# A Mamba and mixture-of-experts layer on one core: the first conv and u in halves, a moved norm, another order of the last sums and of the third output

## The chip, the cores and the metric

The kernel runs on one core of one Trainium2 chip. The metric is the device time of one execution in microseconds. The profile is that of one execution; its span goes from the first to the last instruction of the core.

## The reference

The input x has 4 sequences of 512 tokens and 128 channels, float32. With xn, the layer norm of x, the reference computes x + s * silu(f):

```python
# s: a selective scan (Mamba) over xn
h = layer_norm(xn) * ln_g + ln_b
x, z, dt_raw, res, Bm, Cm, sg = split(h @ in_proj_w.T)  # 4 x 128, 3 x 16
xc = silu(causal_conv(x, width 4) + conv_b);  dt = softplus(dt_raw)
hstate = exp(dt * A) * hstate + dt * Bm * xc            # 128 x 16 states
y = sum(hstate * Cm, states) + xc * D
s_seq = mean(hstate * sigmoid(sg), channels)
y = group_norm(y, 8 groups) * silu(z)
s = concat(y, s_seq) @ out_proj_w.T + res + xn
# f: 16 experts, the best two gated, and two shared ones, over xn
f = xn + sum(gate_e * (xn @ Wr_e + br_e)) + shared(xn)
```

## The kernel before

Channels lie on the 128 partitions, tokens along the free dimension, one sequence being 512 columns. A sequence has 128 channels x 16 states, which are spread as 8 *pairs* of [128, 512] tiles: a pair holds 16 channels x 8 states on the partitions, and k = 0, 1 are the lower and the upper eight states. There are 32 pairs in all (P = 8 b + p). For each pair

- the SP queue spreads 16 rows of dt and of u (= dt * xc) over the partitions (`spread_dt`, `spread_u`, 256 KB each), four buffers ahead;
- ScalarE computes the decays exp(dt * A) into PSUM (`decay`, two of 128x512, `da_rdy`);
- GpSimd multiplies u with the lower B rows and VectorE with the upper ones (`input_product`, tile `db`);
- VectorE runs two scans of 512 steps (`scan`, tile `hs`, `scan_done`);
- GpSimd multiplies the states with the C rows (`outputs`, 128x1024, tile `hc`, `hc_rdy`);
- TensorE sums `hc` into y (`sum_pairs`, bank `y_ps`) and `hs` into the state mean (`pair_mean`, bank `s_ps`). These matmuls have 32 columns of weights, and matmuls of different column groups overlap.

Between these, in the order written out by hand in each engine's `sequence(b, before, after)`, run the projections, norm, conv and router of the next sequence (n = b + 1), the group norm and output projection of the one before (b - 1), and the experts of the current one: a pair of experts needs gate rows spread by the SP queue (`g_bc`, 512 KB), a product on VectorE (`gated`, tile `xg`) and matmuls. Every engine and the SP queue run in program order, and each wait is on a semaphore, so a waiting instruction holds all those behind it.

**Start.** Ahead of pair 0, the first sequence's norm, dt projection, conv (`conv(0, da_ps)`: four taps into one bank), softplus, and the sigmoid of the conv (`conv_out`, `conv_log`, `conv_sigmoid`: Exp, Ln, Exp of 512 columns on ScalarE, tile `sx_t`) are done. VectorE makes xc (L537) and uv (L540), TensorE and ScalarE spread u of pair 0 (L1285 and `first_u`), VectorE makes `first_products` and the first scan. Statistics (`ln_stats`, L331 and L335), rstd (`ln_rstd(1, B - 1)` on ScalarE) and shifts (`shifts(1, B - 1)`, L344) of sequences 1 to 3 are computed at once in this start. ScalarE's `ln1(1)` (L593) normalizes sequence 1 behind the first gate rows, and the exp of the state gate and the decay of pair 1 follow it.

**End.** In the last sequence VectorE adds xn to the third sequence's projection (`plus_u(b - 1)`, L466) ahead of the scan of pair 31; GpSimd multiplies it with the gate (`times_g`), adds x into `o3` (`plus_x`), and SP stores it. Behind that, on GpSimd, come silu(f) of the last sequence (`f_silu`, tile `gf`) and its products with xn and x in halves (`gfx_rdy`, `rest_rdy`). TensorE's last steps are the mean of pair 30, `first_of_last_sums` (pairs 28 to 30), `last_sum` (pair 31; k = 0 from GpSimd, k = 1 from VectorE) and the mean of pair 31, then the output projection in halves in two banks. VectorE turns y into its group norm (L426 to L454), multiplies with silu(z) (L561), and for each half multiplies with `gf` (L566) and adds the rest (L569).

All engine calls of ScalarE go through the helper `go` (L574), all products of GpSimd through `tt` (L895); rows of the profile name these lines, and the tiles tell them apart.

## Time and profile before

| | us |
|---|---|
| median of 2 runs | 189.02 (187.0 to 191.04) |
| the profiled execution | 189.35 |
| its span | 187.6 |
| TensorE busy in the span | 164.7 (88%) |
| VectorE | 161.9 (86%) |
| GpSimd | 153.2 (82%) |
| ScalarE | 123.1 (66%) |
| granted TensorE clock, mean | 0.989 |

The profiled execution lasts 1.75 us longer than its span. PE is TensorE's matmuls, DVE VectorE, ACT ScalarE, POOL GpSimd, SP the queue that issues transfers. A timeline row has the start, the time from there to the end of the last of its xN merged instructions, engine, line, operation, out<-in with shape, and in brackets the idle time before it with what ended it. Matmuls of float32 take two passes and so stand as two records.

### The profile page before, as it was taken

How to read it: one execution, taken by the hardware profiler on the slowest of the kernel's cores; microseconds unless marked ns; L12 is line 12 of the kernel's file. 1: busy time of each engine (PE TensorE's matmuls, PEld its weight loads, DVE VectorE, ACT ScalarE, POOL GpSimd, SP SyncE). 2: the span in 40 equal slices, each digit the busy share in tenths (PEclk: the TensorE clock that was granted, in tenths of full speed). 3: DMA queues.
4: the chain of work that ended last, by engine and by line, in shares of the span. 5: the costliest groups of instructions: out<-in, count | busy, mean ns of one | idle time of the engine just before them, and what ended most of it. 6: DMA issues, size and time to landing. Idle time of an engine off the chain costs nothing. (4 is left out here: it accounts for less than half of the span.)

```text
span 187.6 us, 2607 instructions
## 1 busy us (share of the span) xinstructions
PE 164.7 (88%) x660; PEld 68.8 (37%) x660; DVE 161.9 (86%) x291; ACT 123.1 (66%) x228; POOL 153.2 (82%) x114
## 2 busy tenths in 40 slices
PE   7999889969957999969997999789969985999992
PEld 5753563322412534422342444232412332433351
DVE  3487979698979869999999699999998979998673
ACT  3769795887598566958796759768726362455410
POOL 1031499899995776999999999999999999686890
PEclk9999999999996999999999999999999999999999
DMA  5888959985999999967999999979999999910011
GB/s 156 248 303 202 247 154 304 289 257 126 277 325 264 308 248 253 250 174 166 260 293 285 284 247 242 247 206 261 296 270 318 253 257 311 325 54 2 2 56 56
DMA packets 20335, 42.55 MB, mean 227 GB/s; under 512 B 2352, under 2 KB 5056, under 8 KB 20192
## 3 DMA queue, kind: packets, MB, share of 16 engines
q1 hardware_dynamic: 20000, 42.05, 82.9%
q10 hardware_dynamic: 320, 0.33, 0.7%
q8 instruction: 5, 0.08, 0.2%
q14 instruction: 10, 0.08, 0.1%
HBM read 24.48 MB, written 1.38 MB: 138 GB/s over the span
## 5 line engine op out<-in xcount | busy, mean ns | idle before, releaser
L407 DVE TENSOR_TENSOR_SCAN hs<-da_ps,db 128x512 f32<-128x512 f32 x64 | 74.7, 1208 | 5.0 <-ACT da_ps L574 4.1
L895 POOL TENSOR_TENSOR hc<-hs,c_row 128x1024 f32<-128x1024 f32 (+1 forms) x32 | 74.6, 2333 | 4.3 <-DVE hs L407 3.5
L1113 PE MATMUL f_ps<-xg,wr 128*128 128x512 f32 x128 | 63.4, 622 | 15.0 <-DVE xg L418 15.0
L574 ACT ACTIVATE da_ps<-dt_sp,a_neg 128x512 f32<-128x512 f32 x64 | 42.5, 684 | 18.6 <-DVE hs L407 14.2
L895 POOL TENSOR_TENSOR db<-u_sp,b_row 128x512 f32<-128x512 f32 x31 | 39.4, 1277 | 8.5 <-DMA u_sp<-uv 5.9
L418 DVE TENSOR_TENSOR xg<-g_bc,xn_ps 128x1024 f32<-128x1024 f32 x32 | 38.4, 1202 | 5.8 <-DMA g_bc<-gates 5.7
L1113 PEld LDWEIGHTS f_ps<-xg,wr 128*128 128x128 f32 x128 | 23.1, 193 | 52.7 <-DVE xg L418 30.8
L389 DVE TENSOR_TENSOR db<-u_sp,b_ps 128x512 f32<-128x512 f32 x31 | 21.1, 679 | 0.0
L1122 PE MATMUL s_ps<-hs,cst 128*32 128x512 f32 x128 | 18.9, 604 | 0.0
L1143 PE MATMUL y_ps<-hc,cst 128*32 128x512 f32 x124 | 15.4, 595 | 0.0
L1082 PE MATMUL s_ps<-hpad,wx 128*128 128x512 f32 x24 | 11.1, 605 | 0.0
L1061 PE MATMUL work<-hpad,wrest 128*128 128x512 f32 x18 | 9.5, 610 | 0.0
L895 POOL TENSOR_TENSOR wsum<-ws 128x128 f32<-128x128 f32 x1 | 0.5, 456 | 10.8 <-DMA ws<-in_w_s 10.8
L574 ACT ACTIVATE gr<-y_ps,gve 128x1 f32<-128x1 f32 x4 | 1.0, 261 | 12.1 <-PE y_ps L1174 12.1
L1262 PE MATMUL s_ps<-warm 128*128 128x256 bf16 x36 | 6.7, 369 | 1.1 <-POOL warm L1020 1.1
L1143 PEld LDWEIGHTS y_ps<-hc,cst 128*32 128x32 f32 x124 | 4.0, 109 | 8.6 <-issue 7.1
L593 ACT ACTIVATE xn_tok<-x_tok,nm,r 128x128 f32<-128x128 f32 x16 | 6.6, 480 | 0.7 <-ACT g_rows L574 0.5
L1082 PEld LDWEIGHTS s_ps<-hpad,wx 128*128 128x128 f32 x24 | 4.3, 189 | 6.6 <-issue 5.8
L331 DVE BATCH_NORM_STATS2 st<-x_tok 128x6 f32<-128x128 f32 x16 | 3.5, 280 | 3.7 <-DMA x_tok<-in_x 3.7
L1122 PEld LDWEIGHTS s_ps<-hs,cst 128*32 128x32 f32 x128 | 3.0, 108 | 8.6 <-issue 7.0
L895 POOL TENSOR_TENSOR o<-o,x_ch 128x512 f32<-128x512 f32 (+1 forms) x5 | 5.7, 1154 | 0.1
L1262 PEld LDWEIGHTS s_ps<-warm 128*128 128x128 bf16 x36 | 4.7, 132 | 2.7 <-POOL warm L1020 1.1
(172 smaller groups left out, 237.6 us busy)
## 6 DMA issues: line engine op xcount, KB each, us to landing
g_bc<-gates SPq DMA_DIRECT2D x32, 512.0 KB, 8.1
dt_sp<-dtv SPq DMA_DIRECT2D x32, 256.0 KB, 8.3
u_sp<-uv SPq DMA_DIRECT2D x31, 256.0 KB, 8.9
c_row<-bc SPq DMA_DIRECT2D x6, 256.0 KB, 8.6
x_tok<-in_x SPq DMA_DIRECT2D x4, 256.0 KB, 6.1
wr<-in_w_r SPq DMA_DIRECT2D x1, 1024.0 KB, 8.5
x_ch<-in_xT SPq DMA_DIRECT2D x4, 256.0 KB, 8.4
b_row<-bc SPq DMA_DIRECT2D x3, 256.0 KB, 5.8
```

What stands on the lines that cost most here:

```text
L389: inc(dve.tensor_tensor(db[:, P % DBR, 1, :], u_sp[:, P % RING, :], b_ps[:, :], ALU.mult), "db_second")
L407: inc(dve.tensor_tensor_scan(hs[:, P % RING, k, :], da_ps[:, k * L:(k + 1) * L], db[:, P % DBR, k, :], 0.0, ALU.mult, ALU.add), "scan_done")
L418: inc(dve.tensor_tensor(xg[:, G % XG, :, :], g_bc[:, G % GR, :, :], xn_ps[:, :].unsqueeze(1).to_broadcast([128, 2, L]), ALU.mult), "xg_rdy")
L574: act.activation(dst, src, func, **kw).then_inc(S[name], 1)
L593: ins = act.activation(dst[:, t, :], x_tok[:, k, :], ACT.Identity, scale=r[:, k:k + 1], bias=nm[:, k:k + 1])
L895: pool.tensor_tensor(dst, a, b, op).then_inc(S[name], 1)
L1061: pe.matmul(ps[:, :], w, hpad[:, hcols(n)], start=True, stop=True).then_inc(S[done], 1)
L1082: mm = pe.matmul(ps[:, 0:L], wx[:, k, :], hpad[:, n % KEEP * XP + k:n % KEEP * XP + k + L], start=(k == 0), stop=(k == KW - 1))
L1113: mm = pe.matmul(f_ps[:, :], wr[:, e, :], xg[:, G % XG, k, :], start=False, stop=(e == E - 1))
L1122: mm = pe.matmul(s_ps[copy, :], sel_s[:, k, :], hs[:, P % RING, k, :], start=(q == 0), stop=(q == NQ - 1))
L1143: mm = pe.matmul(y_ps[32 * j:32 * j + 32, :], sel_y[:, w, :], hc[:, P % HCR, k, :], start=(w == 0 and k == 0), stop=(w == 1 and k == 1))
L1262: pe.matmul(ps[:, 0:L // 2], warm[:, 0:128], warm[:, :], start=True, stop=True)
```

## The change

- The first conv is computed in two column halves, in the two halves of `da_ps`, each half with its own signal. Its sigmoid (now `first_sigmoid`), xc, uv (now VectorE's `first_u`), the spread of u by TensorE and its copy (ScalarE's `first_u`) are in halves too, and the second half of the spread goes to the bank `work`, so `gate_rows(0)` waits for both copies.
- ScalarE's order in the start: both sigmoid halves, B rows, router exp, decay of pair 0, u, then rstd of sequences 1 and 2. Their shifts stand behind the first scan on VectorE, and with them the statistics of sequence 3, whose rstd follows `h_out` in pair 1 and whose shifts follow the scan of pair 3.
- In the last sequence VectorE's `plus_u(b - 1)` moves from ahead of the scan of pair 31 to behind the last product, and TensorE's `out_proj(b - 1)` from pair 28 to pair 27.
- TensorE's mean of pair 30 moves behind the last sum.
- GpSimd computes the last sequence's gate and rest first, into `zl` and `sf_t`, and then the third sequence's output, in place in `o1`, from where SP stores it. The last halves no longer wait for that store.

```diff
@@ -86,6 +86,10 @@
         sel_y = cst[:, C_Y:C_Y + 2 * 32].rearrange("p (w m) -> p w m", w=2)
         sel_s = cst[:, C_S:C_S + 2 * 32].rearrange("p (k m) -> p k m", k=2)
         sel_u = cst[:, C_U:C_U + 128]
+
+        def norms(n):
+
+            return (1, 2, 2, 3)[n]
 
         def v(i, n=1):
             return vecs[:, i:i + n]
...
@@ -308,9 +312,10 @@
                     store(b - 2)
                 if p == 5:
                     residual(b)
-            store(B - 2)
+            eng.wait_ge(S["third_rdy"], 1)
+            eng.dma_start(out[:, cols(B - 2)], o1[:, :]).then_inc(S["out_done"], 16)
             for k, half in enumerate(HALVES):
-                eng.wait_ge(S["o3_rdy"], B + k)
+                eng.wait_ge(S["o3_rdy"], B - 1 + k)
                 eng.dma_start(out[:, (B - 1) * L:][:, half], o3[:, half]).then_inc(S["out_done"], 16)
             eng.wait_ge(S["out_done"], 16 * (B + 1))
...
@@ -390,11 +395,20 @@
 
             def first_products():
 
-                dve.wait_ge(S["u0_rdy"], 1)
+                dve.wait_ge(S["u0_rdy"], 2)
                 dve.wait_ge(S["b_row_rdy"], 1)
                 inc(dve.tensor_tensor(db[:, 0, 0, :], u_sp[:, 0, :], b_row[:, 0:L], ALU.mult), "db_first")
                 dve.wait_ge(S["pe_b1"], 1)
                 inc(dve.tensor_tensor(db[:, 0, 1, :], u_sp[:, 0, :], b_ps[:, :], ALU.mult), "db_second")
+
+            def first_u(k, x_done, u_done):
+
+                half = HALVES[k]
+                dve.wait_ge(S["first_sx"], 3 * k + 3)
+                inc(dve.scalar_tensor_tensor(xc[:, half], da_ps[:, k * L:k * L + L // 2], v(V_CB), sx_t[:, half], ALU.add, ALU.mult),
+                    x_done)
+                dve.wait_ge(S[x_done], 1)
+                inc(dve.tensor_tensor(uv[:, half], dtv[:, half], xc[:, half], ALU.mult), u_done)
 
             def scan(P):
@@ -478,6 +492,11 @@
                 for p in range(NP):
                     P = b * NP + p
                     scan(P)
+                    if P == 0:
+                        shifts(1, 2)
+                        ln_stats(3)
+                    if P == 3:
+                        shifts(3, 3)
                     for G in expert_pairs(b, p):
                         gated(G)
                     if P + 1 < PAIRS:
@@ -504,10 +523,11 @@
                             top_eight(n)
                             top_two(n)
                             without_top_two(n)
-                    if p == (7 if after else 6) and before:
+                    if p == 7 and before and after:
                         plus_u(b - 1)
                 if not after:
                     last_outputs()
+                    plus_u(b - 1)
 
             ln_stats(0)
             dve.wait_ge(S["vec_in"], 16)
@@ -530,17 +550,13 @@
             dve.wait_ge(S["sp_pos"], 1)
             dve.wait_ge(S["sp_ln"], 1)
             inc(dve.tensor_tensor(dtv[:, 0:L], spp[:, :], sp[:, :], ALU.add), "dtv_rdy")
-            ln_stats(3)
+            dve.wait_ge(S["dtv_rdy"], 1)
+            first_u(0, "first_xc", "first_uv")
             biased_scores(0)
             score_max(0)
-            dve.wait_ge(S["sx_rdy"], 1)
-            inc(dve.scalar_tensor_tensor(xc[:, 0:L], da_ps[:, 0:L], v(V_CB), sx_t[:, :], ALU.add, ALU.mult), "xc_rdy")
-            dve.wait_ge(S["dtv_rdy"], 1)
-            dve.wait_ge(S["xc_rdy"], 1)
-            inc(dve.tensor_tensor(uv[:, 0:L], dtv[:, 0:L], xc[:, 0:L], ALU.mult), "uv_rdy")
+            first_u(1, "xc_rdy", "uv_rdy")
             exp_sum(0)
             sum_inverse(0)
-            shifts(1, B - 1)
             top_eight(0)
             top_two(0)
             without_top_two(0)
@@ -560,13 +576,13 @@
             dve.wait_ge(S["pe_out"], b)
             inc(dve.scalar_tensor_tensor(yn[:, :], yv[:, :], gc[:, :], zs[:, slot(b)], ALU.subtract, ALU.mult), "yz_rdy")
             dve.wait_ge(S["gf_rdy"], b + 1)
-            dve.wait_ge(S["out_done"], 16 * b)
+            dve.wait_ge(S["out_done"], 16 * (b - 1))
             for k, (ps, half) in enumerate(zip(LAST_BANKS, HALVES)):
                 dve.wait_ge(S["pe_out"], b + 1 + k)
-                inc(dve.tensor_tensor(o3[:, half], ps[:, half], gf[:, half], ALU.mult), "o2_rdy")
-                dve.wait_ge(S["o2_rdy"], b + 1 + k)
+                inc(dve.tensor_tensor(o3[:, half], ps[:, half], zl[:, half], ALU.mult), "last_o2")
+                dve.wait_ge(S["last_o2"], 1 + k)
                 dve.wait_ge(S["rest_rdy"], 1 + k)
-                inc(dve.tensor_tensor(o3[:, half], o3[:, half], o1[:, half], ALU.add), "o3_rdy")
+                inc(dve.tensor_tensor(o3[:, half], o3[:, half], sf_t[:, half], ALU.add), "o3_rdy")
 
         @block.scalar
         def _(act):
...
@@ -646,21 +662,26 @@
                 log1p(n, "sp_exp", "sp_ln", sp[:, :])
 
             def conv_out(n):
-
-                act.wait_ge(S["pe_conv"], n + 1)
-                act.wait_ge(S["ncb_rdy"], 1)
-                if n > 0:
-                    act.wait_ge(S["xc_rdy"], n)
-                bank = s_ps if n else da_ps
-                go("sx_e", sx_t[:, :], bank[:, 0:L], ACT.Exp, scale=-1.0, bias=ncb[:, :])
-                if n > 0:
-                    go("cv_rdy", cv[:, :], bank[:, 0:L], ACT.Identity, bias=v(V_CB))
+                act.wait_ge(S["pe_conv"], n)
+                act.wait_ge(S["xc_rdy"], n)
+                go("sx_e", sx_t[:, :], s_ps[:, 0:L], ACT.Exp, scale=-1.0, bias=ncb[:, :])
+                go("cv_rdy", cv[:, :], s_ps[:, 0:L], ACT.Identity, bias=v(V_CB))
+
+            def first_sigmoid(k):
+
+                half = HALVES[k]
+                act.wait_ge(S["first_conv"], 1 + k)
+                go("first_sx", sx_t[:, half], da_ps[:, k * L:k * L + L // 2], ACT.Exp, scale=-1.0, bias=ncb[:, :])
+                act.wait_ge(S["first_sx"], 3 * k + 1)
+                go("first_sx", sx_t[:, half], sx_t[:, half], ACT.Ln, bias=one_t[:, :])
+                act.wait_ge(S["first_sx"], 3 * k + 2)
+                go("first_sx", sx_t[:, half], sx_t[:, half], ACT.Exp, scale=-1.0)
 
             def conv_log(n):
-                log1p(n, "sx_e", "sx_l", sx_t[:, :])
+                log1p(n - 1, "sx_e", "sx_l", sx_t[:, :])
 
             def conv_sigmoid(n):
-                neg_exp(n, "sx_l", "sx_rdy", sx_t[:, :], sx_t[:, :])
+                neg_exp(n - 1, "sx_l", "sx_rdy", sx_t[:, :], sx_t[:, :])
 
             def z_out(n):
                 act.wait_ge(S["pe_z"], n + 1)
@@ -709,8 +730,9 @@
                     go("c_row_rdy", c_row[:, 0, k, :], bank[:, :], ACT.Copy)
 
             def first_u():
-                act.wait_ge(S["pe_u0"], 1)
-                go("u0_rdy", u_sp[:, 0, :], s_ps[:, :], ACT.Copy)
+                for k, (bank, half) in enumerate(zip((s_ps, work), HALVES)):
+                    act.wait_ge(S["pe_u0"], 1 + k)
+                    go("u0_rdy", u_sp[:, 0, half], bank[:, half], ACT.Copy)
 
             def second_half_b(n):
@@ -829,6 +851,8 @@
                             experts_exp(b - 1)
                     if p == 1 and after:
                         h_out(n)
+                        if not before:
+                            ln_rstd(3, 3)
                     if p == 1 and before:
                         experts_sigmoid(b - 1)
                     if p == 2 and after:
@@ -870,14 +894,14 @@
             xn_out(0)
             softplus_sides(0)
             softplus_log(0)
-            conv_out(0)
-            conv_log(0)
-            conv_sigmoid(0)
+            act.wait_ge(S["ncb_rdy"], 1)
+            for k in range(2):
+                first_sigmoid(k)
+            first_rows()
             rt_exp(0)
-            first_rows()
-            ln_rstd(1, B - 1)
             decay(0)
             first_u()
+            ln_rstd(1, 2)
             first_c()
             gates_out(0)
             gates_to_dram(0)
@@ -939,7 +963,7 @@
                 tt("dtv_rdy", dtv[:, slot(n)], spp[:, :], sp[:, :], ALU.add)
 
             def x_silu(n):
-                pool.wait_ge(S["sx_rdy"], n + 1)
+                pool.wait_ge(S["sx_rdy"], n)
                 pool.wait_ge(S["cv_rdy"], n)
                 if n > 1:
                     pool.wait_ge(S["yv_rdy"], n - 1)
@@ -1037,17 +1061,23 @@
             P = PAIRS - 1
             pool.wait_ge(S["scan_done"], 2 * P + 1)
             tt("last_hc_pool", hc[:, P % HCR, 0, :], hs[:, P % RING, 0, :], c_row[:, b % 2, 0, :], ALU.mult)
-            times_g(b - 1)
-            plus_x(b - 1)
-            f_silu(b)
+
+            pool.wait_ge(S["sf_rdy"], b + 1)
+            pool.wait_ge(S["zs_rdy"], B)
+            tt("gf_rdy", zl[:, :], fv[:, :], sf_t[:, :], ALU.mult)
             pool.wait_ge(S["gf_rdy"], b + 1)
-            pool.wait_ge(S["o3_rdy"], b)
             pool.wait_ge(S["xch_in1"], 32)
             for half in HALVES:
-                tt("gfx_rdy", o1[:, half], xn_ch[:, b % KEEP * L:][:, half], gf[:, half], ALU.mult)
+                tt("gfx_rdy", sf_t[:, half], xn_ch[:, b % KEEP * L:][:, half], zl[:, half], ALU.mult)
             for k, half in enumerate(HALVES):
                 pool.wait_ge(S["gfx_rdy"], 1 + k)
-                tt("rest_rdy", o1[:, half], o1[:, half], x_ch[:, (b % 2) * L:][:, half], ALU.add)
+                tt("rest_rdy", sf_t[:, half], sf_t[:, half], x_ch[:, (b % 2) * L:][:, half], ALU.add)
+
+            times_g(b - 1)
+            pool.wait_ge(S["o2_rdy"], b)
+            pool.wait_ge(S["xch_in0"], 32)
+            pool.wait_ge(S["out_done"], 16 * (b - 1))
+            tt("third_rdy", o1[:, :], o1[:, :], x_ch[:, slot(b - 1)], ALU.add)
 
         @block.tensor
         def _(pe):
@@ -1076,6 +1106,13 @@
                 pe.wait_ge(S["sv_rdy"], n - 1) if n > 1 else pe.wait_ge(S["rt_sc"], 1)
                 flip(n, xh_tok, "xh_tok_rdy", "pe_h", s_ps)
 
+            def first_conv():
+                for i, half in enumerate(HALVES):
+                    for k in range(KW):
+                        mm = pe.matmul(da_ps[:, i * L:i * L + L // 2], wx[:, k, :], hpad[:, half.start + k:half.stop + k], start=(k == 0),
+                                       stop=(k == KW - 1))
+                    mm.then_inc(S["first_conv"], 1)
+
             def conv(n, ps):
                 pe.wait_ge(S["h_rdy"], n + 1)
                 for k in range(KW):
@@ -1129,7 +1166,7 @@
                     if b > 0:
                         pe.wait_ge(S["sv_rdy"], b)
                     if b < B - 1:
-                        pe.wait_ge(S["sx_e"], b + 2)
+                        pe.wait_ge(S["sx_e"], b + 1)
                         pe.wait_ge(S["cv_rdy"], b + 1)
                 for r in range(2):
                     mm = pair_mean(b, q, r)
@@ -1216,8 +1253,6 @@
                         state_mean(b, 0)
                     if p == 4 and not after:
                         state_mean(b, 1)
-                        pe.wait_ge(S["zl_rdy"], B)
-                        out_proj(b - 1)
                     if p == 5:
                         if after:
                             state_mean(b, 1)
@@ -1240,6 +1275,9 @@
                             pe.wait_ge(S["sp_pos"], n + 1)
                             pe.wait_ge(S["sp_abs"], n + 1)
                             project(n, rest_of(W_SG), "pe_sg", work)
+                    if p == 3 and not after:
+                        pe.wait_ge(S["zl_rdy"], B)
+                        out_proj(b - 1)
                     if p == 1 and not after:
                         pe.wait_ge(S["o1_rdy"], b - 1)
                         project(b, rest_of(W_Z), "pe_z", work)
@@ -1271,7 +1309,7 @@
             pe.wait_ge(S["h_rdy"], 1)
             project(0, whead[:, W_DT:W_DT + D], "pe_dt", y_ps)
             pe.wait_ge(S["wx_rdy"], 1)
-            conv(0, da_ps)
+            first_conv()
             pe.wait_ge(S["wrest_in"], 16)
             pe.wait_ge(S["xn_ch_rdy"], 1)
             scores(0, s_ps)
@@ -1281,10 +1319,13 @@
             pe.wait_ge(S["sp_abs"], 1)
             project(0, rest_of(W_C), "pe_c", y_ps)
             pe.wait_ge(S["rt_sc"], 1)
+            pe.wait_ge(S["first_uv"], 1)
+            pe.matmul(s_ps[:, HALVES[0]], sel_u, uv[:, HALVES[0]], start=True, stop=True).then_inc(S["pe_u0"], 1)
+            pe.wait_ge(S["b_row_rdy"], 1)
             pe.wait_ge(S["uv_rdy"], 1)
-            pe.matmul(s_ps[:, :], sel_u, uv[:, 0:L], start=True, stop=True).then_inc(S["pe_u0"], 1)
+            pe.matmul(work[:, HALVES[1]], sel_u, uv[:, HALVES[1]], start=True, stop=True).then_inc(S["pe_u0"], 1)
             project(0, rest_of(W_C + D), "pe_c", f_ps)
-            pe.wait_ge(S["b_row_rdy"], 1)
+            pe.wait_ge(S["u0_rdy"], 2)
             gate_rows(0)
             pe.wait_ge(S["c_row_rdy"], 1)
             keep_clock(8, y_ps)
@@ -1295,9 +1336,9 @@
                 sequence(b, b > 0, b < B - 1)
 
             b = B - 1
-            pair_mean(b, NQ - 1, 0)
             first_of_last_sums()
             last_sum()
+            pair_mean(b, NQ - 1, 0)
             pair_mean(b, NQ - 1, 1).then_inc(S["means_done"], 1)
             pe.wait_ge(S["o1_rdy"], b)
             pe.wait_ge(S["xg_rdy"], PAIRS)
```

## Rows read from the trace of the kernel before

**Rows 1.** Table by stretches: us, busy time by engine, TensorE clock, DMA share, GB/s

```profile
71.81:161.08 89.27, 79.08 (x299) 29.91 (x299) 84.66 (x129) 60.37 (x107) 89.00 (x61) 1.00 0.99 257
```

**Rows 2.** Timeline of GpSimd, where the long busy stretch begins

```profile
71.81 1.27 POOL L895 TENSOR_TENSOR db<-u_sp,b_row 128x512 f32<-128x512 f32 x1 [2.67 <-DMA u_sp<-uv]
```

**Rows 3.** DMA issues at 60 to 61 us: size and us to landing

```profile
u_sp<-uv SPq DMA_DIRECT2D x1, 256.0 KB, 11.2
```

**Rows 4.** Timeline of ScalarE, start

```profile
11.62 0.72 ACT L574 ACTIVATE sp<-sp,one_t 128x512 f32<-128x512 f32 x1
...
13.27 0.69 ACT L574 ACTIVATE sx_t<-da_ps,ncb 128x512 f32<-128x512 f32 x1 [0.93 <-PE da_ps L1082]
13.99 0.72 ACT L574 ACTIVATE sx_t<-sx_t,one_t 128x512 f32<-128x512 f32 x1
14.74 0.63 ACT L574 ACTIVATE sx_t<-sx_t 128x512 f32<-128x512 f32 x1
15.28 0.24 ACT L574 ACTIVATE se<-scm 128x64 f32<-128x64 f32 x1
...
18.24 0.60 ACT L574 ACTIVATE u_sp<-s_ps 128x512 f32<-128x512 f32 x1 [0.41 <-PE s_ps L1285]
...
21.71 1.65 ACT L593 ACTIVATE xn_tok<-x_tok,nm,r 128x128 f32<-128x128 f32 x4 [0.49 <-ACT g_rows L574]
...
23.74 1.29 ACT L574 ACTIVATE da_ps<-dt_sp,a_neg 128x512 f32<-128x512 f32 x2
```

**Rows 5.** Timeline of TensorE, start: the first conv

```profile
9.64 3.60 PE L1082 MATMUL da_ps<-hpad,wx 128*128 128x512 f32 x8
```

**Rows 6.** Timeline of VectorE, start

```profile
13.05 0.86 DVE L331 BATCH_NORM_STATS2 st<-x_tok 128x6 f32<-128x128 f32 x4
13.95 0.38 DVE L335 BATCH_NORM_AGGREGATE mv<-st 128x2 f32<-128x6 f32 x4
...
16.26 0.69 DVE L540 TENSOR_TENSOR uv<-dtv,xc 128x512 f32<-128x512 f32 x1
...
20.19 2.33 DVE L407 TENSOR_TENSOR_SCAN hs<-da_ps,db 128x512 f32<-128x512 f32 x2
...
24.45 2.34 DVE L407 TENSOR_TENSOR_SCAN hs<-da_ps,db 128x512 f32<-128x512 f32 x2 [1.35 <-ACT da_ps L574]
```

**Rows 7.** Timeline of VectorE, end

```profile
171.65 0.66 DVE L389 TENSOR_TENSOR db<-u_sp,b_ps 128x512 f32<-128x512 f32 x1
172.79 0.69 DVE L466 TENSOR_TENSOR o<-work,xn_ch 128x512 f32<-128x512 f32 x1 [0.47 <-PE work L1185]
173.40 2.33 DVE L407 TENSOR_TENSOR_SCAN hs<-da_ps,db 128x512 f32<-128x512 f32 x2
...
177.97 0.75 DVE L426 SCALAR_TENSOR_TENSOR yv<-xc,vecs,y_ps 128x512 f32<-128x512 f32 x1 [1.53 <-PE y_ps L1162]
...
180.58 1.23 DVE L561 SCALAR_TENSOR_TENSOR yn<-yv,gc,zs 128x512 f32<-128x512 f32 x1
183.51 0.42 DVE L566 TENSOR_TENSOR o<-work,gf 128x256 f32<-128x256 f32 x1 [1.70 <-PE work L1320]
```

**Rows 8.** Timeline of GpSimd, end

```profile
171.81 2.38 POOL L895 TENSOR_TENSOR hc<-hs,c_row 128x1024 f32<-128x1024 f32 x1 [1.58 <-DVE hs L407]
174.69 1.28 POOL L895 TENSOR_TENSOR hc<-hs,c_row 128x512 f32<-128x512 f32 x1 [0.50 <-DVE hs L407]
...
179.85 1.41 POOL L895 TENSOR_TENSOR o<-xn_ch,gf 128x256 f32<-128x256 f32 x2
```

**Rows 9.** Timeline of TensorE, the sums of the last sequence

```profile
174.26 2.05 PE L1143 MATMUL y_ps<-hc,cst 128*32 128x512 f32 x12
176.03 1.05 PE L1162 MATMUL y_ps<-hc,cst 128*32 128x512 f32 x2
```

**Rows 10.** DMA issues at 178 us and later: size and us to landing

```profile
out_ch<-o SPq DMA_DIRECT2D x1, 256.0 KB, 2.5
```

## What the change will do to the time

> **What bounds the kernel now.** I read the three-stretch table first, then the timelines of the start and of the end, then the waits. From 71.81 to 161.08 us GpSimd (POOL) is busy 89.00 of 89.27 us, and the DMA share is 0.99 [rows 1]: the middle of the kernel is paced by GpSimd, with VectorE (DVE) 84.66 busy and a full DMA system just behind it. GpSimd enters that stretch when a spread of u lands, after a wait of 2.67 us [rows 2]; that spread was issued in a stretch in which u took 11.2 us to land [rows 3]. So the reader should see three separate pieces: a start of some 70 us in which ScalarE (ACT), VectorE and the DMA queue hand work to each other, a middle that runs at GpSimd's pace whatever reaches it, and an end of 16 us which is a single chain. The change edits the first 34 us and the last 15 us.
>
> **The start, up to the first scan.** Before, ScalarE is done with softplus at 11.62 + 0.72 = 12.34, idles 0.93 for the first conv, then runs the three sigmoid steps 0.69, 0.72, 0.63, starting 13.27 and ending at 15.37 [rows 4]. The conv's passes start at 9.64 and end at 13.24 [rows 5]. In halves the same columns stream through, so the first half is ready near 9.64 + 1.8 = 11.45, ahead of 12.34: the 0.93 of idle goes. What it costs is six instructions in place of three. No ScalarE instruction of 256 columns is in the trace. A 64-column Exp took 0.24 against 0.63 for 512 columns [rows 4], a slope of 0.87 ns a column, so halving takes about 0.22 off: 0.47 + 0.50 + 0.41 = 1.38 a half. Bounds: half of the full price (1.02) and the full price (2.04). I take 1.38, since the row interpolates it. Six of them with gaps of 0.03 from 12.37 end near 15.27, only 0.1 before today's 15.37. But the first half is ready at 13.8, so VectorE does xc and uv of that half meanwhile. The half-width VectorE price is 0.42 [rows 7]. The second half then needs 0.42 + 0.1 + 0.42 after 15.3: uv complete at about 16.25 against 16.26 + 0.69 = 16.95 now [rows 6], 0.7 earlier. The scores and their maximum now stand behind the first half of uv, but they still end near 15.2, and the router's exp stands later on ScalarE than before, so that is hidden.
>
> Behind uv come the router's steps and then the two first products and the scan of pair 0, all in VectorE's order. The copy of u would otherwise be the limit: 18.24 + 0.60 [rows 4] becomes about 18.2, as the four small rstd steps have been moved behind it and each half of the copy is 0.38 (same slope). The scan of pair 0, now at 20.19 [rows 6], starts at about 19.55: a gain of 0.65.
>
> **The start, behind the first scan.** Here is a wait that the change adds. The shifts for sequences 1 and 2 used to be done before the first products. Now they stand behind scan(0) in VectorE's order. ScalarE's normalization of sequence 1 (x4, 1.65) waits for them; it started at 21.71 after a wait for its own gate rows [rows 4]. Scan(0) takes 2.33 and now ends at 19.55 + 2.33 = 21.88; with some 0.2 for the shift and its signal ScalarE starts at 22.1, 0.4 later than now. Queued behind it on ScalarE are the exp for the state gate and the decay of pair 1, today at 23.74, and scan(1) waits for that decay: 1.35 of idle before 24.45 [rows 4, 6]. So scan(1) moves from 24.45 to about 24.85. The statistics of sequence 3 (0.86 + 0.38) [rows 6] move from the idle time before the scores to this same place; together with two shifts and the product of pair 1 they end near 24.2, inside the wait for the decay, and cost nothing. If that cover were gone they would cost 1.2. The rstd steps of sequence 3 stand behind the copy of h in pair 1, four small instructions of about 0.25, before a decay that then waits for a scan anyway: hidden. Its two shifts behind scan(3) are 0.3 on VectorE, in front of a scan(4) for which ScalarE is late: hidden.
>
> **What of the start reaches the middle.** ScalarE and VectorE leave the start 0.4 late. The spreads of u and the gate rows for the DMA queue leave up to 0.6 early, since uv, the copy of u and so the gates are earlier. The stretch ends in a queue of transfers with landings of about 11 us [rows 3], and GpSimd waits for one of these, not for ScalarE [rows 2]. Bounds for this term: -0.6 if the transfers carry their lead through, +0.4 if each is released by the late scans. I take 0, between the two, as the releases alternate.
>
> **The end.** Today VectorE does the product of pair 31 (171.65 + 0.66 = 172.31), then waits 0.47 for the third sequence's projection and adds u (0.69) ahead of scan(31) at 173.40 [rows 7]. The add moves behind the last product. Scan(31) can start at 172.3 and ends at 174.65, 1.1 earlier. Not all of that arrives. GpSimd's last state product waits for its previous one, which runs 171.81 + 2.38 = 174.19 and hangs on scan(30) that hasn't moved; today it starts at 174.69 after 0.50 of idle for the scan [rows 8]. It starts at 174.15 and ends at 175.43 instead of 175.97. On TensorE the sums of pairs 28 to 30 start 174.26 in 12 passes and the last sum starts 176.03, when GpSimd's product arrives [rows 9]. The former take until about 175.6 to be issued. So the last sum can start at 175.6, 0.43 earlier, and with it the y sum at 177.97 [rows 7]. The gain is 0.45; bounds are 0 and 0.54. The mean of pair 30, moved behind the last sum, takes nothing from it: today it runs while TensorE waits for GpSimd's product at 174.19. Behind, it runs beside the mean of pair 31 in other column groups, before s is wanted 1.6 after y: 0. Moving the third sequence's projection to pair 27 changes only the order in a stretch where TensorE has work: 0.
>
> From the y sum to the end (177.97 to 187.60) the chain is VectorE's statistics, the group means, the matmuls, two multiplies and adds of 0.42 [rows 7] and the last store. All of it shifts by 0.45. GpSimd's work for the last sequence now comes first: from 175.7 (when ScalarE's last sigmoid is ready) one product of 1.28, two halves of 1.41 together [rows 8] and two more, ready near 179.8, while it is wanted at 183. Then the third sequence's two products: 179.8 + 2.5 = 182.3, and its store.
>
> **A port.** The multiply with two inputs in SBUF ahead of the last matmuls took 1.23, where the same kind of instruction with one input in PSUM took 0.75 [rows 7]; GpSimd was running from 179.85 [rows 8]. The price of that meeting, 0.48, is in today's span and I leave it in. The Trainium skill (SBUF — State Buffer, its introductory section on the two sides) says that a VectorE instruction with two SBUF inputs and a GpSimd instruction that reads SBUF hold a common port pair exclusively, the first for its whole length. By that rule the multiply, due at 180.15, waits for the third sequence's first product until about 181.05 and ends at 181.8, before its matmul at 182.3, so the sum would be the same; met by the second product it would be rival C.
>
> **Sum.** 189.35 (the profiled execution: span 187.60 plus 1.75 around it) + 0 (start) - 0.45 (end) = 188.9. That execution is 0.33 above the median of the runs shown, 189.02, and these lie between 187.0 and 191.04.
>
> **Forecast and rivals.**
> The forecast, with the start's loss and lead cancelling: 188.9, in its own terms 188.4 to 189.3. Chance 0.5.
> A: the late normalization is carried through. For it: ScalarE runs almost without a gap from 21.71 on, and scan(1) hangs on it. Against it: 89 us at GpSimd's pace in between. Time: 189.35 + 0.4 - 0.45 = 189.3. Chance 0.2.
> B: the transfers' lead wins. For it: the wait that opens the middle is for a transfer. Time: 189.35 - 0.6 - 0.45 = 188.3. Chance 0.12.
> C: the port. The multiply meets the second of GpSimd's late products (181.05 to 182.3) and then needs about 0.6: ready at 182.9 where 182.3 is wanted. It decides when VectorE arrives after 181.05 rather than at 180.15. Time: 189.35 - 0.45 + 0.6 = 189.5. Chance 0.05.
> D, on the slower side: the third sequence's store is now the last but two in the SP queue and is issued at 182.4 instead of 178.57; the kernel ends only when it has landed. It decides from a landing of over 4.8 us (end at 187.15). Quiet, that size took 2.5 [rows 10], which speaks against it. In the loaded stretch of the middle such transfers took 11.2 [rows 3]. With 6 us it would be in at 188.4: 190.1 or more. Chance 0.05.
> E: the middle locks in another way. Its waits for transfers (2.67 in one place alone [rows 2]) could be met or doubled by a shift of some tenths; that is worth up to 2 or more either way. Chance 0.08.
> That the change does nothing that can be measured is contained in all but E: none of the sizes exceeds 1.3 us.
>
> **Chances.** 2% is 3.8 us, about what a measurement of this kernel can tell from no change. No worked case reaches it; only E, with the unevenness of the runs themselves (4 us between the two shown), does. Faster by over 2%: 0.06; within 2%: 0.88; slower by over 2%: 0.06. Range: the cases lie between 188.3 and 190.1, and one median stands to another as unevenly as the runs do, so 187.1 to 190.6.
>
> **What would show it.** In the changed profile: the six half sigmoid steps of about 0.4 to 0.5 starting by 12.4; scan(0) near 19.55 and scan(1) near 24.85, with ScalarE idle before the normalization of sequence 1 and released by VectorE's shift; scan(31) directly behind the product of pair 31, GpSimd's last state product without a wait; the last sum some 0.45 nearer to the end of scan(30); the third sequence's store landed before the last half. The forecast is wrong if GpSimd's busy stretch begins over 0.5 away from 71.8, if the port wait before the last matmuls grows over 1 us, or if the kernel ends on the third sequence's store.

## The result: slower, by more than the worked cases allowed

The changed kernel took 191.16 us in the median of 27 executions (188.54 to 199.8), the kernel before 189.03 us in the median of 26 (186.83 to 196.26). The ratio is 1.0087, 95% interval 1.0051 to 1.0123. The prediction said 188.9, range 187.1 to 190.6: the time is outside, and the sign is the other one. The ratios here and below compare the least disturbed executions of each kernel, and so leave out the changed kernel's five with a mean granted clock under 0.96 (193.98 to 199.8 us, its five slowest), so the median of all executions and the mean granted clock stand beside them.

The profiled execution of the changed kernel is one of its fastest, 188.73 us (span 186.9), 0.62 under the profiled one of before. So the pair of traces alone would have told the opposite of the measurement. The traces show where things went; what they cost needs the many executions.

**The start.** Timeline of ScalarE, changed kernel, the rows that answer to [rows 4]:

```profile
12.30 0.46 ACT L590 ACTIVATE sx_t<-da_ps,ncb 128x256 f32<-128x256 f32 x1
12.79 0.51 ACT L590 ACTIVATE sx_t<-sx_t,one_t 128x256 f32<-128x256 f32 x1
13.33 0.42 ACT L590 ACTIVATE sx_t<-sx_t 128x256 f32<-128x256 f32 x1
...
14.68 0.42 ACT L590 ACTIVATE sx_t<-sx_t 128x256 f32<-128x256 f32 x1
...
17.88 0.37 ACT L590 ACTIVATE u_sp<-work 128x256 f32<-128x256 f32 x1
...
22.77 1.65 ACT L609 ACTIVATE xn_tok<-x_tok,nm,r 128x128 f32<-128x128 f32 x4 [2.25 <-DVE nm L349]
24.33 0.57 ACT L590 ACTIVATE sg_t<-work 128x512 f32<-128x512 f32 x1
24.81 1.28 ACT L590 ACTIVATE da_ps<-dt_sp,a_neg 128x512 f32<-128x512 f32 x2
```

The halves do what they were priced at: 0.46, 0.51 and 0.42 against 0.47, 0.50 and 0.41. But the normalization starts at 22.77, not 22.1. The timeline of VectorE, answering to [rows 6], shows why:

```profile
15.65 0.42 DVE L411 TENSOR_TENSOR uv<-dtv,xc 128x256 f32<-128x256 f32 x1
...
19.49 2.33 DVE L421 TENSOR_TENSOR_SCAN hs<-da_ps,db 128x512 f32<-128x512 f32 x2
21.74 1.08 DVE L349 SCALAR_TENSOR_TENSOR nm<-mv,r 128x8 f32<-128x8 f32 x2
22.74 0.86 DVE L336 BATCH_NORM_STATS2 st<-x_tok 128x6 f32<-128x128 f32 x4
...
25.51 2.34 DVE L421 TENSOR_TENSOR_SCAN hs<-da_ps,db 128x512 f32<-128x512 f32 x2 [0.92 <-ACT da_ps L590]
```

and the timeline of GpSimd over the same time:

```profile
21.45 2.69 POOL L919 TENSOR_TENSOR db<-u_sp,b_row 128x512 f32<-128x512 f32 x2 [2.29 <-DMA u_sp<-uv]
```

Scan(0) starts at 19.49 (19.55 was forecast). The two shifts of 8 columns take 1.08 together, one of them 1.03; in the kernel before the same two shifts, there of 12 columns, took 0.15 and 0.17. GpSimd's first product began at 21.45 and lasts 1.27, to 22.7. Until then VectorE does not get on; e6 below tests whether the product is the reason. So scan(1) moves by 1.06, from 24.45 to 25.51, not by 0.4.

TensorE pays for it too. Its transposes of sequence 1 need the tokens that ScalarE normalizes, and the bank `work`, which ScalarE's exp of the state gate (`sg_t`), queued behind the normalization, reads first. Timelines of TensorE, the changed kernel and the kernel before:

```profile
24.95 0.66 PE L1087 MATMUL work<-cst,xn_tok 128*128 128x128 f32 x4 [2.16 <-ACT sg_t L590]
```

```profile
23.89 0.66 PE L1057 MATMUL work<-cst,xn_tok 128*128 128x128 f32 x4 [0.40 <-ACT sg_t L574]
```

The wait grew from 0.40 to 2.16. This hole of 2.16 us is not in my prediction at all.

**The middle.** Table by stretches, changed kernel, and the row of GpSimd where its long stretch begins, to be held against [rows 1] and [rows 2]:

```profile
71.81:161.08 89.27, 80.52 (x300) 30.80 (x299) 83.62 (x129) 59.79 (x106) 86.47 (x59) 0.98 0.97 256
```

```profile
70.28 1.27 POOL L919 TENSOR_TENSOR db<-u_sp,b_row 128x512 f32<-128x512 f32 x1 [2.02 <-DMA u_sp<-uv]
```

In this execution GpSimd enters its busy stretch 1.5 earlier but is idle for 2.8 of it, where before it was idle for 0.27, so it does not set the pace throughout. Scan(28) begins at 160.12 in both kernels. One pair of traces cannot tell what the start is worth there: e1 below, whose start is that of the kernel before, has scan(28) at 157.94.

**The end.** Timelines of VectorE and GpSimd, answering to [rows 7] and [rows 8]:

```profile
172.21 2.33 DVE L421 TENSOR_TENSOR_SCAN hs<-da_ps,db 128x512 f32<-128x512 f32 x2
174.57 0.69 DVE L488 TENSOR_TENSOR hc<-hs,b_ps 128x512 f32<-128x512 f32 x1
175.18 0.69 DVE L480 TENSOR_TENSOR o<-work,xn_ch 128x512 f32<-128x512 f32 x1
177.40 0.75 DVE L440 SCALAR_TENSOR_TENSOR yv<-xc,vecs,y_ps 128x512 f32<-128x512 f32 x1 [1.54 <-PE y_ps L1199]
...
180.01 1.61 DVE L577 SCALAR_TENSOR_TENSOR yn<-yv,gc,zs 128x512 f32<-128x512 f32 x1
182.94 0.43 DVE L582 TENSOR_TENSOR o<-work,zl 128x256 f32<-128x256 f32 x1 [1.31 <-PE work L1361]
```

```profile
171.79 3.62 POOL L919 TENSOR_TENSOR hc<-hs,c_row 128x1024 f32<-128x1024 f32 x2 [1.57 <-DVE hs L421]
...
179.81 1.26 POOL L919 TENSOR_TENSOR o<-o,gf 128x512 f32<-128x512 f32 x1
181.15 1.60 POOL L919 TENSOR_TENSOR o<-o,x_ch 128x512 f32<-128x512 f32 x1
```

Scan(31) starts 1.19 earlier and GpSimd's last state product follows without a gap. The y sum comes at 177.40 against 177.97, 0.57 earlier, and the last multiplies keep that. The multiply ahead of the last matmuls waits out GpSimd's product (179.81 + 1.26 = 181.07) and takes 1.61 instead of 1.23; it ends at 181.62, its matmul runs at 182.20: harmless, as the prediction had it. The third sequence's store is issued at 182.78 and took 2.5 us to land, as in [rows 10].

### The profile page after: what moved, and what is told of

It reads as the page before. It is cut to its first block, busy times and chain, and to the rows that moved or that the text cites. A ratio compares the mean times of both kernels' runs of the same rounds, so it can differ in the third digit from the quotient of the medians.

```text
span 186.9 us, 2640 instructions
## 1 busy us (share of the span) xinstructions
PE 163.7 (88%) x670; PEld 70.0 (37%) x670; DVE 164.1 (88%) x295; ACT 124.1 (66%) x236; POOL 153.7 (82%) x114
## 4 chain that ended last, share of the span: by engine, by line
PE 36%; DVE 23%; ACT 13%; issue 12%; DMA 11%; ACTq 1%; POOL 1%; DVEq 1%
PE f_ps L1150 15%; DVE hs L421 8%; DVE xg L432 7%; DMA g_bc<-gates 4%; PE s_ps L1119 4%; DMA gates<-g_rows 4%; PE y_ps L1180 4%; ACT da_ps L590 4%; DVE db L394 2%; PE s_ps L1159 2%; ACT sp L590 2%; PE f_ps L1144 2%; DMA dt_sp<-dtv 2%; PE f_ps L1143 1%; DMA x_tok<-in_x 1%
## 5 line engine op out<-in xcount | busy, mean ns | idle before, releaser
L1150 PE MATMUL f_ps<-xg,wr 128*128 128x512 f32 x128 | 64.3, 632 | 13.2 <-DVE xg L432 13.2
L1300 PE MATMUL s_ps<-warm 128*128 128x256 bf16 x36 | 5.7, 328 | 1.1 <-POOL warm L1044 1.1
L590 ACT ACTIVATE zl<-work 128x512 f32<-128x512 f32 x4 | 2.4, 594 | 5.4 <-PE work L1091 5.4
L919 POOL TENSOR_TENSOR zs<-zl,sz_t 128x512 f32<-128x512 f32 x4 | 5.1, 1273 | 0.0
```

The lines of the kernel that those rows point to most:

```text
L590: act.activation(dst, src, func, **kw).then_inc(S[name], 1)
L919: pool.tensor_tensor(dst, a, b, op).then_inc(S[name], 1)
L1150: mm = pe.matmul(f_ps[:, :], wr[:, e, :], xg[:, G % XG, k, :], start=False, stop=(e == E - 1))
L1300: pe.matmul(ps[:, 0:L // 2], warm[:, 0:128], warm[:, :], start=True, stop=True)
```

## The experiments

What each showed, with its profiled execution's row for the start. The wait is TensorE's idle time before the transposes of sequence 1. The clock is the mean over the executions of the granted TensorE clock (1.00 is full speed), and the next column counts executions under 0.96; for the changed kernel both go over 28 executions, the median over 27. The kernel before, run beside the others, had medians of 190.43 (32 executions, clock 0.984), 190.04 (29, 0.986) and 190.28 (23, 0.981) in the three groups e1 to e4, e5 to e8 and e9 to e12, and none of these 84 under 0.96. Of its 26 executions beside the changed kernel no clock is on record.

| kernel | executions | median us | ratio (95%) | clock | under 0.96 | wait | scan(1) |
|---|---|---|---|---|---|---|---|
| changed | 27 | 191.16 | 1.0087 (1.0051, 1.0123) | 0.970 | 5 | 2.16 | 25.51 |
| e1 end alone | 12 | 188.08 | 0.9979 (0.9932, 1.0025) | 0.979 | 0 | 0.39 | 24.67 |
| e2 start alone | 9 | 192.18 | 1.0149 (1.0049, 1.0248) | 0.973 | 1 | 2.37 | 25.61 |
| e3 norm not moved | 12 | 188.93 | 0.9926 (0.9860, 0.9992) | 0.982 | 0 | 0.40 | 23.66 |
| e4 shifts before scan(0) | 12 | 186.9 | 0.9916 (0.9873, 0.9958) | 0.982 | 0 | 0.39 | 23.98 |
| e5 hole filled | 12 | 188.71 | 1.0046 (0.9995, 1.0097) | 0.984 | 0 | 0.63 | 25.69 |
| e6 GpSimd held | 12 | 189.07 | 0.9944 (0.9858, 1.0030) | 0.979 | 2 | 1.69 | 24.92 |
| e7 norm moved alone | 6 | 193.0 | 1.0219 (1.0140, 1.0298) | 0.971 | 2 | 2.24 | 26.44 |
| e8 norm in idle places | 12 | 188.53 | 1.0014 (0.9961, 1.0068) | 0.989 | 0 | 0.40 | 24.81 |
| e9 changed, again | 6 | 194.23 | none | 0.970 | 1 | 2.14 | 25.43 |
| e10 as e5, beside e9 | 12 | 189.08 | 1.0028 (0.9982, 1.0075) | 0.981 | 0 | 0.23 | 25.38 |
| e11 e7, hole filled | 6 | 190.78 | 1.0130 (1.0058, 1.0202) | 0.978 | 0 | 0.25 | 26.52 |
| e12 norm split | 12 | 188.41 | 0.9889 (0.9811, 0.9966) | 0.981 | 0 | 0.39 | 23.84 |

### Which part: e1 to e3

e1 is the kernel before with the edits of the end only: `plus_u` behind `last_outputs`, `out_proj` at pair 27, the mean of pair 30 behind the last sum, GpSimd's new order and `third_rdy`. e2 is the changed kernel with these undone.

> Only the edits of the end, on the start of the kernel before (the first conv, u and the norm as before). If the loss of the change lies in its start (theory S), this one is faster than the kernel before by the 0.5 to 0.6 us that the end of the profiled executions shows (ratio near 0.997), with the y sum near 177.4 if scan(28) stays at 160.1. If the loss lies in the end (theory E: the new order of the last sequence), it is slower, ratio near 1.008.

> Only the edits of the start, with the end of the kernel before. Theory S: slower by the whole loss of the change and the 0.6 us that the end gives: 1.6 + 0.6 us, ratio near 1.012, scan(1) near 25.5. Theory E: the same as before or faster, ratio 0.995 to 1.000.

e1: 0.9979, and e2: 1.0149. The end gives a little (its interval includes 1), and the loss lies in the start. Theory E falls. e3 splits the start; its edit of the changed kernel on VectorE (with rstd back ahead of the decay of pair 0 on ScalarE):

```diff
                     scan(P)
-                    if P == 0:
-                        shifts(1, 2)
-                        ln_stats(3)
-                    if P == 3:
-                        shifts(3, 3)
...
+            ln_stats(3)
             first_u(0, "first_xc", "first_uv")
...
             sum_inverse(0)
+            shifts(1, B - 1)
             top_eight(0)
```

> The changed kernel with the statistics, rstd steps and shifts of sequences 1 to 3 put back ahead of the first products, the halves and the new end kept. Theory S1 (within the start the moved norm is the cause): scan(1) at 24.0 or earlier instead of 25.5, and the ratio to the kernel before falls to about 0.995. Theory S2 (the halves are the cause, since they send the spreads of u and the gate rows earlier against the scans): the ratio stays near 1.009.

Scan(1) is at 23.66 and the ratio is 0.9926: with halves and new end but the norm where it was, the kernel is no slower than before, and by its ratio a little faster. Theory S1 holds, S2 falls.

### Where in the move: e4, e7 and e8

e4 puts only the first shifts elsewhere:

```diff
             first_products()
+            shifts(1, 2)
...
                     if P == 0:
-                        shifts(1, 2)
                         ln_stats(3)
```

> The changed kernel with the shifts of sequences 1 and 2 ahead of the first scan instead of behind it, all else kept. They no longer meet GpSimd's product of pair 1, which in the changed kernel runs from 21.45 to 22.7 while the second shift waits. Scan(0) 0.3 later (19.8), ScalarE's normalization of sequence 1 at about 20.95, behind its own transfer, instead of 22.77, scan(1) near 23.7. Theory S1: ratio to the kernel before 0.993 to 0.997. Theory S2: it stays near 1.009.

> The kernel before with nothing but the moved statistics, rstd steps and shifts. Theory S1: it carries the loss alone. Scan(0) ends at 22.5 and GpSimd's products of pairs 1 and 2 run from 22.2 to 24.8, so the shift waits for the first of them until 23.4 and the normalization starts near 23.5; scan(1) near 26.2, TensorE idle for nearly 3 us; ratio 1.012 to 1.02. If it needs the halves to do harm, the ratio is 1.000 to 1.005.

e4 gave 0.9916: one line moved across one scan, against the changed kernel's 1.0087. e7, the kernel before with only the move, gave 1.0219, the worst of all and somewhat over the 1.012 to 1.02 expected, so the move needs no halves to do harm. With them (e2, 1.0149) it may do less, since scan(0) ends earlier; the two intervals overlap. e4 still has shifts behind scan(3). Its timeline of VectorE:

```profile
33.52 3.05 DVE L349 SCALAR_TENSOR_TENSOR nm<-mv,r 128x4 f32<-128x4 f32 x2
```

and of GpSimd:

```profile
32.94 2.37 POOL L919 TENSOR_TENSOR hc<-hs,c_row 128x1024 f32<-128x1024 f32 x1
35.26 1.29 POOL L919 TENSOR_TENSOR db<-u_sp,b_row 128x512 f32<-128x512 f32 x1
```

Two operations on four columns took 3.05 us there, each until one of GpSimd's products was over. I had written 0.3 for them and called them hidden. e8 takes these away too:

> The changed kernel with the statistics of sequence 3 back before the scores, the rstd steps of sequences 1 to 3 together behind the copy of u, and all shifts between the first products and the first scan, where GpSimd is idle: no shift meets a product of GpSimd, neither behind scan(0) nor behind scan(3), where the two of sequence 3 took 1.1 us in the changed kernel and 3.05 in the kernel with only the first shifts moved. Scan(0) near 20.1, scan(1) near 23.8, scan(4) near 37. Ratio to the kernel before 0.988 to 0.994, no slower than the two kernels that undo one part of the move (0.9926, 0.9916).

It missed: 1.0014. Its raw statistics stood ahead of the first half of xc, and in the profiled execution scan(0) was at 20.73 rather than 20.1 and scan(1) at 24.81 rather than 23.8; scan(4) came at 38.09 rather than 37. By the median of all executions (188.53 against 190.04) it is faster than before, by the ratio it is not; I leave it as inconclusive.

### The port: e6

```diff
             best_gates(0)
+            pool.wait_ge(S["ln2_shift"], 2)
             input_product(1)
```

> The changed kernel in which GpSimd's product of pair 1 waits until VectorE has made the shifts of sequences 1 and 2. Theory P (the second shift, of 8 columns, waited for the port that this product held until 22.7): both shifts take 0.3 instead of 1.08, the normalization starts at 22.1 instead of 22.77 and scan(1) at 24.85 instead of 25.5; TensorE's hole shrinks to 1.5 us; GpSimd's product starts at 22.0. If the shift is late for another reason, it stays 1.0 long. The ratio: 1.003 to 1.006 under theory L, with scan(1) 0.65 earlier; under theory K it depends on whether the clock falls in the shorter hole.

Timeline of VectorE, of ScalarE and of GpSimd in e6, one row or two of each:

```profile
22.01 0.21 DVE L349 SCALAR_TENSOR_TENSOR nm<-mv,r 128x8 f32<-128x8 f32 x2
```

```profile
22.18 1.65 ACT L609 ACTIVATE xn_tok<-x_tok,nm,r 128x128 f32<-128x128 f32 x4 [1.78 <-DVE nm L349]
```

```profile
22.30 2.68 POOL L919 TENSOR_TENSOR db<-u_sp,b_row 128x512 f32<-128x512 f32 x2 [3.61 <-DVE nm L349]
```

With GpSimd held back by 0.85 the shifts take 0.21 and scan(1) is at 24.92, near the 24.85 of my sum. So the meeting with GpSimd's product accounts for at least 0.6 of the 1.06, and the place in the order for the rest. It is nearer to 0.86 from one scan to the next: scan(0) of e6 starts at 19.76, 0.27 later than in the changed kernel, and from there to scan(1) it takes 5.16 instead of 6.02. The expectation named the second shift; it is the first that waits, since ScalarE is released by it only at 22.77 in the changed kernel. The ratio, 0.9944, is under the 1.003 to 1.006 that lateness alone let me expect, with an interval too wide (0.9858 to 1.0030) to weigh the 0.6 by itself.

The Trainium skill (SBUF — State Buffer, section "SBUF: two separate sides") states that a VectorE instruction with two SBUF inputs and a GpSimd instruction that reads SBUF take a shared port pair exclusively, whichever starts first for its whole length. The traces agree: 0.15 us of work waited 1.03, and 3.05 for two behind two products. I had applied the rule to the multiply at the end, where it changed nothing, and not to the shifts that the change moves.

### TensorE's clock: e5, e9, e10 and e11

Two theories stand against each other here. By K the loss comes from TensorE's clock, which falls in or behind the hole; by L it comes from the lateness of scan(1), carried through. e5 and e10 are the changed kernel with the hole filled by 17 more of the short matmuls that the kernel already uses there (`keep_clock`), e11 the same on e7 (29 for 10); e9 is the changed kernel unedited:

```diff
             project(0, rest_of(W_SG), "pe_sg", work)
-            keep_clock(10, y_ps)
+            keep_clock(27, y_ps)
```

> The changed kernel with 27 warm-up matmuls in place of 10 behind the first projection for the state gate, 17 more, some 1.9 us, which fill the 2.16 us in which TensorE stands idle from 22.8 to 24.95 while it waits for the late normalization; they delay nothing, since the next transposes start at 24.95. Theory K (the loss is TensorE's clock, which falls in or after this hole in a part of the executions): the granted clock never falls between 24 and 40 us, times over 194 us disappear, ratio to the kernel before 0.997 to 1.002. Theory L (the loss is the lateness of scan(1), carried through): scan(1) stays at 25.5 and the ratio at 1.007 to 1.011.

> The changed kernel itself, on the same chip as the next ones. Both theories: slower than the kernel before, ratio 1.005 to 1.015, a mean granted clock of about 0.970 over its executions against 0.984 of the kernel before, some executions under 0.96.

> The changed kernel with 17 more warm-up matmuls in TensorE's hole, as e5, now beside the changed kernel on one chip. Theory K (the clock): 1.5 to 2.5 us under the changed kernel in the median of all executions, mean granted clock 0.983 or more, no execution under 0.96. Theory L (lateness alone): within 0.5 us of it, with a like clock.

> The kernel before with the moved norm alone (ratio 1.022, mean clock 0.971 in e7), and TensorE's hole filled by 19 more warm-up matmuls. Scan(1) stays near 26.4. Theory K: the ratio falls to 1.000 to 1.010, the clock does not fall between 24 and 40 us. Theory L: it stays at 1.018 to 1.025, for scan(1) is 1.8 us later than in the kernel before.

Tables by stretches, columns as in [rows 1]; the third from the right is the granted clock. The changed kernel in e9, two stretches right behind its hole:

```profile
24.00:28.00 4.00, 2.63 (x20) 2.18 (x21) 3.07 (x4) 4.00 (x10) 4.00 (x3) 0.93 0.66 167
28.00:32.00 4.00, 4.00 (x12) 1.97 (x10) 3.97 (x6) 3.55 (x10) 4.00 (x4) 0.65 1.01 300
```

e10, with the hole filled:

```profile
24.00:28.00 4.00, 3.27 (x28) 2.47 (x25) 3.07 (x4) 4.00 (x10) 3.74 (x4) 1.00 0.68 175
28.00:32.00 4.00, 3.99 (x13) 1.66 (x12) 3.97 (x7) 3.92 (x11) 4.00 (x4) 1.00 1.01 304
```

e7, the norm moved alone:

```profile
24.00:28.00 4.00, 2.12 (x11) 1.73 (x12) 3.04 (x10) 4.00 (x10) 4.00 (x3) 0.76 0.40 118
28.00:32.00 4.00, 4.00 (x17) 3.28 (x18) 3.80 (x6) 2.82 (x6) 3.74 (x3) 0.50 0.95 253
```

and e2, the start alone:

```profile
28.00:32.00 4.00, 4.00 (x15) 2.45 (x14) 3.81 (x6) 2.83 (x9) 4.00 (x4) 0.50 1.02 303
32.00:36.00 4.00, 4.00 (x5) 1.34 (x5) 4.00 (x7) 1.36 (x3) 3.76 (x3) 0.50 1.06 287
```

0.50 is the lower level of the clock, 1.2 instead of 2.4 GHz. Of the five profiled executions in which TensorE had stood idle for over 2 us before the transposes (changed, e2, e7, e9) or 1.69 (e6), three show a fall within the next few us (e2, e7, e9). Of the nine with a wait of 0.23 to 0.63 none does before 40 us. Over all executions the link is clearer: of the 61 in these five rows of the table (28 of the changed kernel) 11 have a mean clock under 0.96, and of the 174 others (the other rows, and the kernel before beside them) none. TensorE's timeline of e9 and e10, and the scan that waits for what follows it, scan(4) on VectorE, show what a fall costs on the spot. e9 (the window cuts its last TensorE row off, 5 of 8 matmuls):

```profile
24.87 0.66 PE L1087 MATMUL work<-cst,xn_tok 128*128 128x128 f32 x4 [2.14 <-ACT sg_t L590]
...
29.46 1.70 PE L1143 MATMUL f_ps<-xn_ch,wsum 128*128 128x512 f32 x2
31.09 1.12 PE L1144 MATMUL f_ps<-g_rows,br 16*128 16x512 f32 x2
32.14 2.41 PE L1119 MATMUL s_ps<-hpad,wx 128*128 128x512 f32 x5
```

```profile
40.17 2.34 DVE L421 TENSOR_TENSOR_SCAN hs<-da_ps,db 128x512 f32<-128x512 f32 x2 [1.92 <-ACT da_ps L590]
```

e10:

```profile
24.82 0.66 PE L1087 MATMUL work<-cst,xn_tok 128*128 128x128 f32 x4 [0.23 <-ACT sg_t L590]
...
28.62 1.02 PE L1143 MATMUL f_ps<-xn_ch,wsum 128*128 128x512 f32 x2
29.58 1.12 PE L1144 MATMUL f_ps<-g_rows,br 16*128 16x512 f32 x2
30.63 3.70 PE L1119 MATMUL s_ps<-hpad,wx 128*128 128x512 f32 x8
```

```profile
38.66 2.34 DVE L421 TENSOR_TENSOR_SCAN hs<-da_ps,db 128x512 f32<-128x512 f32 x2 [1.53 <-ACT da_ps L590]
```

The conv starts at 32.14 instead of 30.63, and scan(4) at 40.17 in e9 and 38.66 in e10, 1.5 later. In e7 scan(4) is at 42.08 against 39.79 in e11, 2.3 later; in e2 it is at 43.61. The end of the kernel did not show the 1.5 in this pair: the two profiled executions took 189.01 (e9) and 189.06 (e10). No execution under 0.96 was profiled, so where the clock fell in those, and for how long, is not shown.

Over all executions: e9 194.23 (1.021 times the kernel before beside it, more than the 1.005 to 1.015 expected) and e10 189.08 in the median on one chip, mean clock 0.970 and 0.981 (0.983 was expected of e10 under K). e11 against e7: 190.78 and 193.0, ratio 1.013 against 1.022. No execution of e5, e10 or e11 is under 0.96. So theory K holds at least in part. By the ratios the fill brings back 0.4 of the loss where the norm alone is moved, and a half to two thirds of it in the changed kernel (1.0087 to 1.0046 and 1.0028), with intervals that still touch. By the medians it brings back more: e5 and e10 are 1.3 and 1.2 us under the kernel before beside them, where the changed kernel is 2.1 over it and e9 3.95.

What is left for theory L depends on the same choice. e5 gave a ratio between the ranges of the two theories (1.0046), and so did e11 (1.013). e3, e4 and e12, which differ from e5 and e10 in the lateness of scan(1) (1.4 to 2.0 us) and, like them, have no long hole, are at 0.989 to 0.993 while e5 and e10 are above 1: by the ratios the lateness costs about 0.01. By the medians e3 and e12 are 1.5 and 1.9 us under the kernel before, hardly more than e5 and e10, and only e4 is clearly lower (3.5). So a cost of the lateness is likely, and its size is not shown. With six executions each, e9 and e11 give the direction rather than the size. Not tested is whether 17 more matmuls change anything in a kernel without the hole; the mean clock of e5 and e10 (0.984, 0.981) is not above that of the kernel before beside them (0.986, 0.981).

### A faster version: e12

e8 with the statistics of sequence 3 in two pieces:

```diff
-            ln_stats(3)
+            ln_raw(3)
             first_u(0, "first_xc", "first_uv")
...
             sum_inverse(0)
+            ln_mean_var(3)
             top_eight(0)
```

> A version meant to be faster than both kernels: e8 with the statistics of sequence 3 cut in two, their four raw ones (0.86) behind softplus's sum, their means and variances (0.38) in VectorE's wait for the router's probabilities. Scan(0) near 19.8, shifts without a port wait, scan(1) near 23.9, TensorE's wait before the transposes 0.4. Ratio to the kernel before 0.988 to 0.995, mean clock 0.985 or more.

Scan(0) at 19.76, scan(1) at 23.84, the shifts (12 columns, two) 0.24 long: each as expected. The ratio, 0.9889, interval 0.9811 to 0.9966, is under both kernels; the mean clock, 0.981, is less than the 0.985 expected. Its median is 188.41 beside 190.28 for the kernel before. e4 is as good within the intervals, and so is e3, which leaves the norm where it was: that splitting the statistics adds anything to the halves and the new end is not shown.

## Why the prediction was wrong, step by step

- **Halves.** Right in their sizes: 0.46, 0.51, 0.42 on ScalarE, 0.42 to 0.48 on VectorE; scan(0) at 19.49 for 19.55.
- **The wait behind scan(0).** Found and placed rightly, and mis-sized: "some 0.2 for the shift and its signal" was 1.03, since the shift has two SBUF inputs and met GpSimd's product of pair 1 (from 21.45). The halves did not bring this about, as product and scan(0) came forward together: in e7, without them, the two shifts took 1.15 behind a product begun at 22.37. 0.4 became 1.06; e6 gives 0.47 without the meeting.
- **What is queued behind it.** I followed the wait to ScalarE and scan(1) and not to TensorE, whose transposes need the same normalization. Its wait grew from 0.40 to 2.16, and no rival had the clock in it. Filling that hole brought back a half to two thirds of the loss by the ratios (e5, e10), and all of it by the medians. It is the step that is missing.
- **The shifts behind scan(3).** Called hidden at 0.3. They took 1.1 in the changed kernel and 3.05 in e4. In the changed kernel scan(4) still waits for ScalarE (0.65), so they cost little there; their part in e4 was not measured alone.
- **What reaches the middle.** This is the term of the sum that failed: "+ 0 (start)", taken between -0.6 and +0.4, because GpSimd was busy for 89 of 89.27 us in one execution. e2 measures it: the start alone costs a ratio of 1.0149, some 2.8 us (0.9 to 4.7 by its interval; 1.75 by the medians). The lead of the transfers did not cancel it. What it consists of is the hole and its clock and, by the ratios, the lateness of scan(1), in shares that are open. Rival A, with a chance of 0.2, carried the lateness through, at +0.4 and without the hole. The prediction's own sign of being wrong was met in the trace: GpSimd's long stretch begins at 70.28 instead of 71.8. Rival E had a size of up to 2, but the doubled waits for transfers that it named are not in the trace: GpSimd's opening wait was 2.67 before and is 2.02.
- **The end.** Forecast 0.45, measured 0.57 in the profiled executions; e1's 0.9979 is of that size, though its interval includes 1. Moving the pair mean and the projection cost nothing visible, and rivals C and D did not come.
- **The range.** It took 187.0 to 191.04 as a spread about a fixed centre. The change widened and shifted the spread itself: 5 of 28 executions with a clock under 0.96 against none of 84 of the kernel before in the later groups.

The profiled execution came out at 188.73, beside the 188.9 of the sum. That is no support for the sum, as a term of +1.06 stood where 0.4 did.

What stays open is why the clock falls in some executions with the hole and not in others (the changed kernel's profiled one has it at 1.00 up to 36 us), and how the clock, the lateness of 1 us and the transfers share the loss.

## What to carry to other kernels

When a small step moves behind a long one, follow its result to every engine that reads it, TensorE first: a gap that opens there can cost more, by the clock, than the delay itself, and warm-up matmuls sized to the old gap have to be sized to the new one. Here moving one call, the shifts of sequences 1 and 2, back across one scan turned the change from 1.0087 to 0.9916 (e4). Look also at what GpSimd runs at the new place: a VectorE step of 0.15 us with two SBUF inputs can wait for a whole product. And do not treat an early delay as absorbed because a later stretch looks full in one trace; compare many executions, since here the pair of profiled ones had the opposite sign.

## What the runs showed of the hardware that I had not expected

A shift on 8 columns took 1.03 us beside a running GpSimd product, where two took 0.21 together without one (e6), and two on 4 columns took 3.05. The granted clock fell to its lower level in three of five profiled executions behind an idle time of TensorE of 1.7 to 2.4 us, once for the whole of 28 to 36 us (e2), and 17 to 19 short warm-up matmuls in the gap (1.9 to 2.1 us) were enough that none of the three traces with them had a fall there, and none of the 30 executions with them a mean clock under 0.96.
